# The third group of probability transposes moved behind the first third of attended

**Profile.** How to read it: one execution, slowest core, us unless ns; L and a number is a source line. 1 busy time by engine, 2 the same in 40 slices (tenths; PEclk the granted TensorE clock), 3 DMA queues, 4 the chain that set the end, 5 groups by cost and what they waited for, 6 DMA issues and landing times.

```text
span 524.9 us, 14506 instructions
## 1 busy us (share of the span) xinstructions
PE 511.0 (97%) x6010; PEld 298.8 (57%) x6010; DVE 367.8 (70%) x643; ACT 176.9 (34%) x357; POOL 26.7 (5%) x75
## 2 busy tenths in 40 slices
PE   8989999999999999999999999999999999999996
PEld 7466366574746557473645647474655747364544
DVE  2778686859496776949687694949767693957622
ACT  2164507052341606133250705234160613425020
POOL 1100000001000000100000000100000010000000
PEclk9999999999999999999999999999999999999999
DMA  8992791928557291937639192755829194670000
GB/s 310 402 350 114 258 358 43 425 87 317 199 213 319 87 421 41 378 136 270 262 144 388 27 422 100 308 207 205 327 82 420 47 370 147 258 259 17 20 19 17
DMA packets 21687, 115.15 MB, mean 219 GB/s; under 512 B 2977, under 2 KB 2977, under 8 KB 9379
## 3 DMA queue, kind: packets, MB, share of 16 engines
q1 hardware_dynamic: 21658, 114.81, 56.5%
q10 hardware_dynamic: 6, 0.00, 0.0%
HBM read 111.13 MB, written 3.67 MB: 219 GB/s over the span
## 4 chain that ended last, share of the span: by engine, by line
PE 94%; ACT 2%; DVE 2%; DMA 1%; issue 0%; ACTq 0%; POOLq 0%; POOL 0%
PE scores L719 32%; PE attended L698 32%; PE bank_c L671 11%; PE scores L759 3%; PE bank_a L729 3%; PE bank_a L730 3%; PE bank_a L733 3%; PE scores L683 3%; PE bank_a L656 2%; ACT xnT L326 2%; PE bank_b L683 1%; DMA gain_in<-in_L_ffn_scale 1%; DVE turned L435 1%; PE bank_b L747 1%; PE bank_a L739 0%
## 5 line engine op out<-in xcount | busy, mean ns | idle before, releaser
L420 DVE STREAM_TRANSPOSE turned<-keys 128x768 f32<-128x768 f32 x240 | 219.8, 952 | 7.3 <-DMA keys<-in_ctx 3.8
L719 PE MATMUL scores<-turned,qT 32*56 32x384 f32 (+1 forms) x4096 | 169.6, 478 | 0.1
L698 PE MATMUL attended<-keys,probsT 125*56 125x512 f32 x768 | 168.2, 594 | 1.3 <-ACT probsT L326 1.3
L719 PEld LDWEIGHTS scores<-turned,qT 32*56 32x56 f32 x4096 | 98.0, 124 | 73.6 <-issue 27.9
L698 PEld LDWEIGHTS attended<-keys,probsT 125*56 125x56 f32 x768 | 51.7, 130 | 105.5 <-issue 103.8
L326 ACT ACTIVATE qT<-qT 32x448 f32<-32x448 f32 (+3 forms) x170 | 93.9, 553 | 23.9 <-DVE qT L470 16.8
L326 ACT ACTIVATE xnT<-bank_a 128x448 f32<-128x448 f32 x16 | 8.7, 543 | 242.7 <-PE bank_a L656 242.7
L671 PE MATMUL bank_c<-xnT,wqk 128*128 128x112 f32 x496 | 59.4, 278 | 3.8 <-ACT xnT L326 3.8
L477 DVE TENSOR_REDUCE gmax<-scores 120x4 f32<-120x1536 f32 x16 | 28.1, 1758 | 47.3 <-PE scores L719 47.3
L671 PEld LDWEIGHTS bank_c<-xnT,wqk 128*128 128x128 f32 x496 | 56.6, 192 | 7.1 <-ACT xnT L326 7.1
L362 ACT ACTIVATE probs<-scores,ebias 120x512 f32<-120x512 f32 x48 | 32.4, 683 | 14.9 <-DVE ebias L484 14.9
(11 more groups left out here) (80 smaller groups left out, 299.7 us busy)
## 6 DMA issues: line engine op xcount, KB each, us to landing
keys<-in_ctx SPq DMA_DIRECT2D x95, 1024.0 KB, 8.1
x_norm<-in_x SPq DMA_DIRECT2D x32, 112.0 KB
x_res<-in_x SPq DMA_DIRECT2D x32, 112.0 KB
out<-x1n SPq DMA_DIRECT2D x32, 112.0 KB
keys<-in_L_xattn_Wk SPq DMA_DIRECT2D x2, 512.0 KB, 5.5
keys<-in_L_xattn_Wq SPq DMA_DIRECT2D x2, 512.0 KB, 6.5
keys<-in_L_ffn_sign SPq DMA_DIRECT2D x1, 1024.0 KB, 21.7
keys<-in_ctx SPq DMA_DIRECT2D x1, 896.0 KB
```

The lines of the kernel that those rows point to most:

```text
L420: nc.vector.transpose(turned[:, j, :, :, :].rearrange("p b k c -> p (b k) c"), keys[par][:, :, :, QUAD * j:QUAD * (j + 1)].rearrange("p b ...
L698: mm = pe.matmul(attended[b * HALF:b * HALF + T, :], probsT[0:Q, k, b * HALF:b * HALF + T], keys[par][0:Q, b, k, :], start=(k == 0), stop= ...
L719: mm = pe.matmul(columns[b * HALF:b * HALF + T, :, 0:n], qT[rows, (j - i) % QUADS, j // QUADS, b, :], turned[rows, j, b, :, 0:n], start=(j ...
```

**Timings so far.**

| what | before |
|---|---|
| time, median of 3 runs | 525.46 us (525.43 to 526.41) |
| time of the profiled execution | 526.69 us |
| its span | 524.9 us |
| TensorE matmul (PE) busy | 511.0 us, 97% |
| TensorE weight load (PEld) busy | 298.8 us, 57% |
| VectorE (DVE) busy | 367.8 us, 70% |
| ScalarE (ACT) busy | 176.9 us, 34% |
| chain that ended last, PE's share | 94% |
| granted TensorE clock, mean | 1.00 |

**Computes.**

```python
def attention(text, features):
    Q = einsum('btx,dx->btd', text, Wq) + bq
    K = einsum('bpx,dx->bpd', features, Wk) + bk
    attn = softmax(einsum('btd,bpd->btp', Q, K) / sqrt(512))
    return einsum('btp,bpd->btd', attn, features)

x = x + attention(layernorm(x), ctx_4096)
x = x + einsum('bsi,io->bso', layernorm(x), sign) * softplus(scale)
```

**Modification.**

`transpose_probs` and `attend` take a list of groups. TensorE now transposes groups 0 and 1, multiplies the first third of attended, transposes group 2, and multiplies the other two thirds. The waits and the work of each group stay as they were, as does the order of every other engine.

```diff
-            def transpose_probs(p):
-                for g in range(GROUPS):
+            def transpose_probs(p, gs):
+                for g in gs:
...
-            def attend(p, par):
-                if is_first(p):
+            def attend(p, par, gs):
+                if gs[0] == 0 and is_first(p):
                     pe.wait_ge(crep_ready, 1)
-                else:
+                elif gs[0] == 0:
                     pe.wait_ge(x1_ready, p)
-                for g in range(GROUPS):
+                for g in gs:
                     pe.wait_ge(probsT_copied, p * GROUPS + g + 1)
...
-                transpose_probs(p)
-                attend(p, par)
+                transpose_probs(p, (0, 1))
+                attend(p, par, (0,))
+                transpose_probs(p, (2,))
+                attend(p, par, (1, 2))
```

**Outcome.** New time over old: 1.0228, so slower.

| what | before | after |
|---|---|---|
| time, median | 525.93 us (4 runs) | 538.54 us (4 runs) |
| ratio after / before | | 1.0228, 95% interval 1.0212 to 1.0244 |
| time of the profiled execution | 526.69 us | 538.69 us |
| its span | 524.9 us | 536.9 us |
| PE busy | 511.0 us | 517.9 us |

The kernel became 2.3% slower. By the ratio that is 12.0 us, and the span grew by as much. The instructions are the same, 14,506 in both, so no work was added. Yet PE's busy time grew by 6.9 us: part of the loss is not idle time. The same matmuls fill more time there, mainly because their records overlap less.

A forecast was written before the change was run, and what follows sets the result against it. TensorE, busy 97% of the span, was taken to bound the kernel. 15 steps losing 0.36 us each (5.4 us) plus 0.6 us in the first sum to 6.0 us, giving 531.5 us, range 528.6 to 534.0.

The forecast's parts named there:

- both terms: Each of 15 steps: 0.21 us idle before attended plus 0.15 us for transposes among attended's matmuls, 0.36 us together.
- The wait: Before attended: four transposes no longer hide group 0's copy, so TensorE stands idle 0.21 us, new in each step.
- the price of the break: Inside attended: four moved transposes between half-array matmuls take 0.58 us in place of 0.43, as behind the scores; 0.15 us added.
- The later third copy: On ScalarE: it ends near 270.6, the queries' spread near 275.4, ahead of the scores at 276.6, over 1 us to spare.
- The strongest way to no loss: At attended: copy signals before its record ends, transposes slip in without shape penalty; order neutral, 525.5 us; same given 4%.

**Why the prediction missed: both terms were right in kind and half their size.**

**What holds the kernel, and which way it goes.** The forecast said that TensorE stands in the chain without a gap where the change acts, so that anything put on it lengthens the step, 16 times. That held: the time went from 525.93 to 538.54 us.

**The main cause.** A middle step became 0.73 us longer (30.03 to 30.76 us) in two pieces of nearly the same size, a wait and a break, and each was seen by itself.

The wait: attended's first third waits for the copy of group 0, which only one group of transposes now hides. That costs 0.32 us idle, and 0.07 us by which attended otherwise begins before the record of the last transpose ends. With group 0 transposed earlier, so that its copy is hidden again, and the break left in, a middle step took 30.40 us, 0.36 less, and the ratio to the kernel before fell from 1.0228 to 1.0121, a gain of 5.6 us. 14 middle steps of 0.36 us are 5.0; the rest lies within the intervals. (It is 0.36 and not 0.39, as the rest of that kernel's step took some 0.02 us more.)

The break: it costs 0.35 us in a step even where nothing waits. In that same kernel, attended and the moved transposes took 3.58 + 0.63 + 7.01 = 11.22 us, against 10.44 + 0.43 = 10.87 before. It still took 532.25 us, 6.4 us above before by its ratio.

In the first step, where a copy was waited for before too, the moved transposes and the break add 0.78 us. The last step lost 0.50 us: before, its transposes of groups 1 and 2 took 1.09 us and not 0.87, and after the change its wait is only 0.10 us. The sum is 14 x 0.73 + 0.78 + 0.50 = 11.5 us; the measured ratio gives 12.0, its interval 11.1 to 12.8.

**The step that failed: the price of the break.** The forecast saw that attended's matmuls use halves of the array and transposes all of it, and took 0.15 us for the change, from four transposes that followed the scores. That was one change of shape. Transposes inside attended make two: into the full array (0.63 us in place of 0.43, 0.20 more) and back (7.01 us for two thirds behind transposes, 6.87 behind matmuls that also use halves: 0.14 more). Together it is 0.34 us, over twice the term. That the shape is what costs was tested: with group 2 turned by plain matmuls on the halves of the array, interrupting attended cost 0.06 us in place of 0.42 (the 0.07 us of overlap lost behind the wait is in both), and the loss against the same matmuls ahead of attended was 6.5 us, which the wait nearly fills. Transposing as such is free of this: four transposes between plain matmuls that also use the whole array took their usual 0.43 us, and the matmuls behind them 0.93 us against 0.92. The Trainium skill states the rule on its page "TensorEngine Tiling (Array Packing)", under Tiling Modes, Key Properties: a change of the tiling mode, and not just of the tile, drains TensorE. The traces agree: over the change the weight loader stood still for 0.82 us, and within one shape 0.26.

**The second step that failed: the wait, 0.21 us in the forecast, 0.39 measured.** The start and length of the copy were right, but the forecast let attended begin 0.04 us after the copy's end, as the query matmuls do behind another copy. Attended began 0.14 us after it, which makes the idle time 0.32 us. The forecast also left out the 0.07 us of overlap that a wait takes away. Both could have been read from the kernel before, where attended waited for its copy in the first step; the chain of waits of that kernel (start us, us, what):

```profile
54.63 0.58 ACT probsT L326
55.21 0.14 issue
55.35 10.51 PE attended L698 x48
```

There are the 0.14 us. And here is attended in a middle step of that kernel, where it waits for nothing (timeline of TensorE):

```profile
265.12 1.04 PE L683 MATMUL scores<-ident,probs 120*125 120x120 f32 x8
266.09 10.51 PE L698 MATMUL attended<-keys,probsT 125*56 125x512 f32 x48
```

It is 10.51 us long in both places, but here it begins at 266.09, 0.07 us before the transposes' record ends at 266.16. Why the delay behind a copy differs stays open: in a kernel with the copies in the order 2, 0, 1 and attended in one piece, attended followed its copy by 0.04 us in the middle steps and by 0.14 in the first.

**What held besides.** The later third copy delays nothing: the forecast left over 1 us between the end of the queries' spread on ScalarE and the next scores. In the changed kernel's timeline of ScalarE the spread ends at 280.85 us, and the scores begin at 282.46:

```profile
275.49 0.57 ACT L326 ACTIVATE probsT<-scores 125x480 f32<-125x480 f32 x1 [3.99 <-PE scores L683]
276.08 4.77 ACT L326 ACTIVATE qT<-qT 32x448 f32<-32x448 f32 x8
```

The strongest way to no loss (the copy signals early, and the transposes slip in without a penalty for their shape) did not come about in either half.

**What to carry to other kernels.**

Matmuls placed between others are priced by their own duration and by the shape on both sides: where the neighbours use parts of the array and the newcomer all of it, count the change twice, in and out. Work that stands between a producer and its consumer may be the cover of a copy on another engine; before moving it, add up what is left of that cover. And take the delay of a wait from the same pair of instructions, if the pair waits anywhere in the trace, even once in the first step. Give it as a range: one pair here showed 0.04 and 0.14 us.

**What the runs showed of the hardware.**

- A change from half-array matmuls to full-array transposes cost 0.20 us, and the change back 0.14 us. PE counts as busy through both, so the loss doesn't show as idle time of PE: its busy time grew from 511.0 to 517.9 us with the same instructions.
- Half-array matmuls of another kind can stand inside a run of half-array matmuls for little more than their own time: interrupting attended with them cost 0.06 us, no more than the overlap lost behind the wait that stood there too, where full-array transposes cost 0.42.
- Full-array transposes between full-array plain matmuls cost only their own time: 0.43 us, with 0.93 us for the four matmuls behind them against 0.92 without.
- Matmuls that follow others without a wait overlap them by their records: attended begins at 266.09, and the transposes before it end at 266.16. Behind a wait this 0.07 us is lost. Attended by its own record takes 10.51 us either way.
